# Third layer's expert weights: the next step's gate and up load is issued in front of this step's down load

### Which function is being tuned?

```python
def _L2_ffn_ref(hidden_states, gate_weight, gate_up_proj, down_proj):
    B, S, H, I, E, K = (4, 256, 256, 512, 8, 2)
    x = hidden_states.reshape(-1, h)
    probs = jax.nn.softmax(x @ gate_weight.T, axis=-1)
    top_v, top_i = jax.lax.top_k(probs, K)
    top_v = top_v / top_v.sum(axis=-1, keepdims=True)
    combine_w = jnp.einsum('tke,tk->te', jax.nn.one_hot(top_i, E), top_v)
    def expert_step(acc, inp):
        gu, dp, w = inp
        gate, up = jnp.split(x @ gu.T, 2, axis=-1)
        hidden = jax.nn.silu(gate) * up
        y = hidden @ dp.T
        return (acc + w[:, None] * y, None)
...
x = x + _L2_ffn_ref(_L2_cond_ref(x, ...), L2_ffn_gate_weight, L2_ffn_gate_up_proj, L2_ffn_down_proj)
```

### What was edited?

The owners of steps 0 and 1 are read first, those of step b+2 in step b. In each step the gate/up load of step b+1 is issued before the down load of step b; before, it came behind it. The wait for the gathered rows (`xb_in`) stays for step 0 alone, in front of the gate/up load of step 1. No load, slot or product is added or removed, and the other engines' programs are the same.

```diff
             owner = {}
             sp.wait_ge(sem("owner_step"), 3)
+            for b in range(2):
+                owners(b)
+            up_weights(0)
             for b in range(NB):
-                owners(b)
-                up_weights(b)
-                if b < 3:
-                    sp.wait_ge(sem(f"xb_in{b}"), 16)
+                if b + 2 < NB:
+                    owners(b + 2)
+                if b == 0:
+                    sp.wait_ge(sem("xb_in0"), 16)
+                if b + 1 < NB:
+                    up_weights(b + 1)
                 down_weights(b)
                 if b in (8, 14):
                     ternary_in((1, 8, 14).index(b))
```

### Where does the old version spend its time?

One profiled execution on the slowest core, in us unless ns is written; L12 is line 12 of the kernel. 1 busy time (PEld: TensorE's weight loads), 2 busy tenths in 40 slices (PEclk: granted clock), 3 DMA queues, 4 the chain that ended last, 5 costly groups with the idle time before them and its releaser, 6 DMA issues.

```text
span 458.3 us, 6718 instructions
## 1 busy us (share of the span) xinstructions
PE 393.6 (86%) x2020; PEld 243.4 (53%) x2027; DVE 326.1 (71%) x617; ACT 233.6 (51%) x463; POOL 247.3 (54%) x346
## 2 busy tenths in 40 slices
PE   7798999999899999867948697997798799986895
PEld 7676787555455556535834342453344355552553
DVE  5997779999999999798883553455525542028995
ACT  6633682667666667568854231232222223329884
POOL 5473036686879995238406362774647428204641
PEclk9999999999999999989967997999989999999999
DMA  7900006357554554291112659419644800050011
GB/s 227 410 12 0 1 1 222 135 183 229 183 176 181 207 184 149 70 418 67 47 46 74 228 180 373 145 42 343 225 156 147 306 24 25 26 194 0 11 36 46
DMA packets 20962, 65.63 MB, mean 143 GB/s; under 512 B 3104, under 2 KB 7584, under 8 KB 18240
## 3 DMA queue, kind: packets, MB, share of 16 engines
q1 hardware_dynamic: 17920, 58.92, 35.9%
q0 software_dynamic: 1920, 5.25, 3.4%
q10 hardware_dynamic: 1088, 1.05, 0.7%
HBM read 104.40 MB, written 4.85 MB: 238 GB/s over the span
## 4 chain that ended last, share of the span: by engine, by line
PE 46%; DVE 27%; issue 16%; DMA 4%; POOL 3%; ACT 3%; SPq 1%; DVEq 0%; POOLq 0%; ACTq 0%
PE bank L2009 16%; PE bank L2030 9%; PE bank L1785 4%; DVE hx L1310 4%; DVE fw L1099 4%; DVE bw L1102 3%; PE bank L2020 2%; PE bank L1630 2%; PE bank L1631 2%; PE bank L1632 2%; DVE fw L1107 2%; PE bank L1707 2%; DVE gl L1589 2%; PE bank L1854 2%; PE bank L1882 1%
## 5 line engine op out<-in xcount | busy, mean ns | idle before, releaser
L2009 PE MATMUL bank<-gu,xbT 128*64 128x512 f32 x320 | 77.1, 624 | 13.8 <-issue 9.9
L1785 PE MATMUL bank<-hx,w2raw 128*128 128x512 f32 x128 | 67.2, 607 | 4.1 <-DVE hx L1310 3.3
L1525 DVE TENSOR_TENSOR hm<-bank,sl 128x512 f32<-128x512 f32 x20 | 13.8, 691 | 69.7 <-issue 48.0
L823 ACT ACTIVATE rl<-bank 128x512 f32<-128x512 f32 x64 | 38.1, 595 | 37.9 <-PE bank L1632 37.1
L2009 PEld LDWEIGHTS bank<-gu,xbT 128*64 128x64 f32 x320 | 26.6, 143 | 51.7 <-issue 50.1
L1630 PE MATMUL bank<-xlhi,w1hi 128*128 128x512 f32 x64 | 49.3, 771 | 0.0
L1310 DVE TENSOR_TENSOR hx<-bank,cwb 128x512 f32<-128x512 f32 x64 | 41.9, 658 | 3.1 <-ACT bank L827 2.9
L2030 PE MATMUL bank<-dn,hT 128*64 128x256 f32 x320 | 38.9, 384 | 3.0 <-ACT hT L946 0.7
L604 POOL DMA_INDIRECT y_rows<-yb,dest_i x20 | 22.5, 1124 | 32.9 <-ACT yb L952 32.6
L1107 DVE RECIPROCAL fw<-fw 128x256 f32<-128x256 f32 x23 | 39.8, 1729 | 0.0
L827 ACT ACTIVATE bank<-rl 128x512 f32<-128x512 f32 x64 | 38.1, 596 | 0.0
(11 more groups left out here) (305 smaller groups left out, 902.1 us busy)
## 6 DMA issues: line engine op xcount, KB each, us to landing
gu<-in_gu SPq DMA_DIRECT2D x44, 1024.0 KB
dn<-in_dn SPq DMA_DIRECT2D x44, 512.0 KB
cwb<-cw_rows SPq DMA_DIRECT2D x32, 512.0 KB, 4.1
traw<-in_t SPq DMA_DIRECT2D x3, 1024.0 KB, 6.3
w1raw<-in_w SPq DMA_DIRECT2D x8, 256.0 KB, 4.8
w2raw<-in_w SPq DMA_DIRECT2D x8, 256.0 KB, 4.4
kT<-in_kt SPq DMA_DIRECT2D x4, 256.0 KB, 5.2
x<-in_x SPq DMA_DIRECT2D x2, 512.0 KB, 6.7
```

What stands on the lines that cost most here:

```text
L823: act.activation(rl[:, u % 3, :], bank[u % 4][:], ACT.Relu).then_inc(sem("r_ready"), 1)
L1785: pe.matmul(bank[4 + s][:], w2raw[:, e // 4 % 2, e % 4, :], hx[:, 0, u % 4, :], start=(e == 0), stop=(e == E0 - 1), skip_group_check=True) ...
L2009: ins = pe.matmul(bank[2 * (b % 2) + up][part(g), :], xbT[:, b % 2, k, part(g)], gu[:, 2 * g + b % 2, k, up * I2:up * I2 + I2], start=(k = ...
```

### How long did it take before?

| | us |
|---|---|
| median of 3 runs | 463.95 (462.67 to 465.93) |
| profiled execution, its own time | 460.04 |
| its span | 458.3 |
| steps of the third layer, first gate/up to last down product | 248.1 to 398.7 of the span |
| distance between gate/up starts of undisturbed steps (steps 6, 7, 8: 294.21, 300.52, 306.83) | 6.31 |
| TensorE busy | 393.6 (86%) |
| VectorE, ScalarE, GpSimd busy | 326.1, 233.6, 247.3 |

### What did the forecast say?

TensorE was taken to set the pace in the third layer, with its stops for late gate/up weights on the chain of waits. A gain of 15.1 + 3.5 - 1 = 17.6 us led to 446.4 us, range 442.8 to 451.5.

### What happened to the run time?

The edit saved 4.9% of the run time.

The kernel is faster: 440.89 us (440.29 to 441.57) against 463.31 us (462.35 to 465.93), a ratio of 0.951 with a 95% interval of 0.947 to 0.955. The profiled execution took 440.29 us with a span of 438.6; before it was 460.04 with 458.3. The forecast was 446.4 us, in a range that began at 442.8.

The account below looks back on a forecast made before the run.

Parts of the forecast that it names:

- The main cause: Third layer: TensorE stands at steps 1, 4, 9, 11, 14 and 15 until new gate/up weights land, together 16.6 us.
- the time of issue: Step 11: load stood behind step 10's down load; with the change it goes out about 8.7 us before it is wanted.
- Down loads behind gate/up cost nothing: Third layer's steps: down loads are wanted over 10 us after issue, so their new place costs nothing.
- The stops: Six stops in the third layer: 16.6 us less 1.5 kept at step 1, so 15.1 us removed.
- new ones: New small stops of TensorE after the change: 1 us left for them, taken off the gain.
- The low clock: Gate/up products of steps 4 and 11 ran slow after stops; 4.2 us could return, 3.5 counted.
- The tail: Behind the steps: the scatter and the final layer follow TensorE and move with it.
- 17.6 us: Whole gain forecast for the kernel: 15.1 for stops plus 3.5 for clock less 1 for new small stops.

Follow-up runs that it names:

- the late issue: Changed kernel, but SyncE waits for the down products of two steps back before issuing the next gate/up load, then the down load: 444.73 us, ratio 0.959.

### Why was the prediction right in direction and too small?

**The main cause held.** The prediction said that TensorE stands six times for gate/up weights that have not landed, and that the change lands them in time. That is what happened. Its idle time in front of the gate/up products and the small product fell from 17.1 to 1.3 us, and the products, without low clock, from 77.1 to 72.7 us. With the weight changes left out altogether, in the old order, the kernel took 439.45 us; with the change it takes 440.89. So the late data was all that the old order cost, and all but 1.4 us of it is recovered.

**Which part of the change does it: the prediction's reason was incomplete.** It explained the stops by the time of issue: a gate/up load waited behind the down load for the down products, and with the change would go out 8.7 us ahead of use (measured at step 11: 9.1). That is the whole story only where no bytes stood in front, as at step 4. With the owners read ahead and the old order the kernel took 458.08 us, about 7 less than the 464.9 us of the kernel before, run beside it (5 less when the three longest of its 13 runs are left out). With gate/up in front of down, yet still held until the same down products were done, it took 444.73 us, another 13 less. Letting it go early gave the last 4, made up of a 2.1 us stop at step 4 and a 1.8 us wait at step 16 for ternary weights that came last in the late issue. The 13 us come from the place in the queue, which does two things: the load goes out 0.7 to 1.5 us earlier, and the bytes of down and ternary weights no longer pass ahead of the weights that TensorE waits for. At steps 5, 9 and 15, which lost stops of 2.6 to 2.9 us, the bytes are the larger part: at least 2.0 to 2.3 us less from issue to use, against 1.1 to 1.5 us of earlier issue. The sizes depend on the order in which the parts are added: the new order alone, with the owners read in the path, took 440.36 us, all of the gain. The Trainium skill ("DMA: Bandwidth & Descriptors", section "Queues, rings and completion order") says that each DMA engine consumes descriptors in ring order; the traces agree: with 1 MB of another load in front, step 9's weights took 7.8 us from issue to use, and with it behind, 5.8 us or less.

**Down loads behind gate/up cost nothing: right.** The prediction held that the down weights are wanted so late that they can wait. TensorE stood 3.0 us in front of down products before and after.

**The stops, sized a little low.** The prediction took 15.1 us for them, kept 1.5 us at step 1 and set 1 us aside for new ones. Step 1 kept 0.83, no new stop came, and each stop removed also gave back about 0.2 us of overlap between neighbouring products: 0.9 in all. The stops with that overlap gave 16.7 us.

**The low clock: right as a difference, but no price of its own at step 4.** The prediction counted 3.5 of 4.2 us for steps 4 and 11, and 4.4 came back. But with the late loads kept and TensorE filled with other products during the stops, step 4 ran at full clock (3.65 us for its products, not 6.53) and the kernel took 463.11 us, a ratio of 1.000 (0.995 to 1.004): TensorE then stood 2.82 us at step 5. The low clock had hidden the next stop, and there it could be won only together with the data. Whether the 1.3 us of low clock at step 11 cost time of their own stays open, as the interval is wider than that.

**The tail: moved with TensorE, apart from chance.** The prediction let the scatter and the final layer move with TensorE and put nothing on them. Behind the layer the profiled execution took 1.5 us more than before, with a granted clock of 0.79 in its last 9.8 us instead of 1.00. The unchanged kernel does this too: in a second profile its end ran at 0.82, and the part behind the layer took 60.8 us, not 59.6. So these 1.5 us are the luck of which executions were profiled. Together the profiled executions differ by 19.8 us where 17.6 were forecast, which from 463.95 would give 444.2, inside the range.

**The step that failed: 17.6 us, read in one quick execution, taken off a median.** The terms of the sum come from a profiled execution of 460.04 us, and the sum was subtracted from a median of 463.95; the time fell by 23.1 us from there (by 22.4 from 463.31, the median with one run more). The kernel before scatters, 459.3 to 467.8 us over 13 runs, and the profile was one of its quick executions. The changed kernel does not (440.3 to 441.6, its profiled execution 440.29). So from the prediction's base the median fell by 3.3 us more than the profiles did (23.1 us against 19.8). That, and the 2.2 us by which 19.8 exceeds 17.6, is the whole miss of 5.5 us.

Where the 3.3 us lie is known in part. In eight profiles, two of the kernel before and one each of the changed kernel and of five variants, the time outside the layer's steps is 307.7 to 310.4 us, whatever the order of the loads; the profile that the prediction read has the 307.7, a second one of the same kernel 310.4, the changed kernel 309.3. So about 1.6 us are the luck of that one profile, outside the layer. Inside it the second profile took 1.1 us more (151.7 against 150.6), with another stop longer and the clock low at another step. An estimate from these two gives 2.7 of the 3.3 us; what the unprofiled executions did is not shown.

### What carries over to other kernels?

On this kernel's queue, issuing loads in the order in which they are wanted paid for their bytes as well as for their waits: a load that is wanted later should not stand in front of the one that the next product needs. When a stop is shortened, look at the next load before counting the gain: time won at one step (a higher clock, an earlier issue) reappears as a stop at the next as long as the data lands late. And when a profiled execution lies well off the median of the other runs, a sum read in it does not belong to that median: profile the kernel once more before subtracting, or leave room on that side.

### What did the runs show of the hardware?

- With TensorE's operands on their way in time, the DMA engines ran 8 us at 99% and 391 GB/s while gate/up products kept their 3.63 to 3.65 us at full clock: this traffic did not slow TensorE.
- The clock fell at different steps in two executions of one kernel: 4 and 11, then 4 and 15, after stops of 2.5 to 3.8 us; stops of 3.4 and 3.5 us at step 1 left it at 1.00, and so did stops of 3.3 and 3.4 us at steps 11 and 9 of the second. The Trainium skill ("TensorE: Matmul & The Clock Gate", section "What's actually happening") says that the activity window runs freely and the cold part therefore varies from run to run. The two profiles vary in this way; they do not show why.
- The same load took 6.1 us from issue to first use in one execution and 8.3 in another of nearly the same kernel (step 9). The kernels whose late loads stop TensorE spread over 2.2 us (4 runs) to 8.5 us (13 runs), those with next to no stop over 1.3 to 1.5 us (4 runs each).
